# One wide transpose and four sends for the row maxima of an attention block

**Trace summary.** How to read it: one execution, slowest core, us unless ns; L and a number is a source line. 1 busy time by engine, 2 the same in 40 slices (tenths; PEclk the granted TensorE clock), 3 DMA queues, 4 the chain that set the end, 5 groups by cost and what they waited for, 6 DMA issues and landing times.

```text
span 93.9 us, 2962 instructions; the slowest of 8 cores (92.9 to 93.9 us)
## 1 busy us (share of the span) xinstructions
PE 84.8 (90%) x1144; PEld 47.5 (51%) x1144; DVE 69.4 (74%) x155; ACT 65.5 (70%) x126; POOL 50.2 (54%) x112
## 2 busy tenths in 40 slices
PE   3998995999999979979999999998999999999920
PEld 2787740564442757534425444443543474767820
DVE  4778751599999989989999999999992360522380
ACT  0677896437662749938949989979959999993400
POOL 7899985694048803733643834736516645362000
PEclk9999999999999999999999999999999999999999
DMA  1884034443424341423322100000000000030004
GB/s 36 228 202 120 0 83 96 100 88 69 104 58 104 72 87 41 105 59 88 89 63 66 23 7 4 0 7 4 0 14 0 0 4 7 0 112 7 0 0 112
DMA packets 7437, 5.30 MB, mean 56 GB/s; under 512 B 1536, under 2 KB 7168, under 8 KB 7424
## 3 DMA queue, kind: packets, MB, share of 16 engines
q1 hardware_dynamic: 6864, 4.59, 21.0%
q10 hardware_dynamic: 560, 0.52, 2.1%
HBM read 1.38 MB, written 0.52 MB: 20 GB/s over the span
## 4 chain that ended last, share of the span: by engine, by line
PE 48%; SPq 26%; DVE 13%; issue 4%; ACT 2%; DMA 2%; POOL 1%; DVEq 0%; POOLq 0%
SPq L278 24%; PE banks L743 16%; DVE rowmax L518 9%; PE banks L719 9%; PE banks L751 6%; PE banks L692 5%; PE banks L598 4%; PE banks L653 3%; PE banks L628 2%; SPq L287 2%; DMA stack<-mT_sb 2%; DVE mT_sb L536 2%; PE banks L670 1%; PE banks L639 1%; PE banks L647 1%
## 5 line engine op out<-in xcount | busy, mean ns | idle before, releaser
L417 ACT ACTIVATE probs<-banks 128x512 f32<-128x512 f32 x80 | 41.8, 610 | 8.1 <-PE banks L719 7.6
L518 DVE TENSOR_REDUCE rowmax<-banks 128x2 f32<-128x1024 f32 (+3 forms) x64 | 43.9, 742 | 1.1 <-PE banks L700 0.8
L374 POOL TENSOR_SCALAR_AFFINE_SELECT probs<-probs 128x256 f32<-128x256 f32 (+1 forms) x56 | 23.8, 439 | 25.3 <-ACT probs L417 25.2
L743 PE MATMUL banks<-probs,v_cols 128*32 128x256 f32 (+3 forms) x288 | 21.9, 410 | 0.0
L719 PE MATMUL banks<-stack 64*64 64x512 bf16 (+3 forms) x256 | 18.7, 304 | 1.3 <-DMA stack<-mT_sb 1.2
L692 PE MATMUL banks<-stack 64*64 64x64 bf16 (+7 forms) x256 | 15.8, 292 | 0.7 <-DVE rowmax L518 0.5
L692 PEld LDWEIGHTS banks<-stack 64*64 64x64 bf16 x256 | 6.8, 104 | 12.5 <-issue 5.7
L719 PEld LDWEIGHTS banks<-stack 64*64 64x64 bf16 x256 | 7.1, 105 | 10.1 <-ACT probs L417 3.5
L743 PEld LDWEIGHTS banks<-probs,v_cols 128*32 128x32 f32 x288 | 7.2, 108 | 6.0 <-issue 4.1
L700 PE MATMUL banks<-diag,ident_b 64*64 64x128 bf16 (+1 forms) x160 | 9.8, 206 | 0.0
L536 DVE STREAM_TRANSPOSE mT_sb<-max_parts 32x32 bf16<-32x32 bf16 x32 | 6.4, 200 | 3.6 <-POOL max_parts L236 3.1
(11 more groups left out here) (79 smaller groups left out, 85.9 us busy)
## 6 DMA issues: line engine op xcount, KB each, us to landing
stack<-parts SPq DMA_DIRECT2D x48, 64.0 KB, 2.1
x_nat<-in_x SPq DMA_DIRECT2D x1, 256.0 KB, 6.4
stack<-mT_sb SPq DMA_DIRECT2D x16, 4.0 KB
y<-y_sb SPq DMA_DIRECT2D x1, 256.0 KB, 3.6
y<-y_sb SPq DMA_DIRECT2D x2, 128.0 KB, 2.1
wg_int<-in_wg ACTq DMA_DIRECT2D x1, 192.0 KB, 4.7
wu_int<-in_wu ACTq DMA_DIRECT2D x1, 192.0 KB, 5.8
wd_int<-in_wd SPq DMA_DIRECT2D x1, 192.0 KB, 6.1
```

The lines of the kernel that those rows point to most:

```text
L374: nc.gpsimd.affine_select(out=part, in_=part, compare_op=ALU.is_ge, fill=0.0, base=0, pattern=[[0, part.shape[1]], [1, 128]], channel_mult ...
L417: nc.scalar.activation(probs[n % 2][:, i, :], bank[BANK["key", m][0]], ACT.Exp, scale=float(E) ** -0.5).then_inc(exp_done, 1)
L518: last = nc.vector.tensor_reduce(rowmax[:, n % 2, :, group], psum[:, first:first + 2, col:col + width], AXIS_X, ALU.max)
L743: last = mm(dst[32 * c:32 * c + 32, a:z], v_cols[b][:, j, f, sub, c, :], probs[n % 2][:, 2 * r + side, col:col + z - a], start=sub == 0 an ...
```

**Starting point.**

- three runs: 95.57, 102.58, 102.6 us
- profiled execution, time: 95.67 us
- its span, slowest core: 93.9 us
- PE busy: 84.8 us (90%)
- DVE busy: 69.4 us (74%)
- ACT busy: 65.5 us (70%)
- POOL busy: 50.2 us (54%)
- chain that ended last, by engine: PE 48%, SPq 26%, DVE 13%
- sends of maxima: 16 of 4 KB

**Task.**

```python
xn = _layernorm(x, axis=-1)                                  # x: (16, 512, 128) f32
q, k, v = (jnp.einsum('bld,dhe->blhe', xn, W) for W in (Wq, Wk, Wv))
a = jnp.einsum('bqhd,bkhd->bhqk', q, k) / Dh ** 0.5
a = softmax(where(tril, a, NEG_INF))
s = jnp.einsum('blhe,hed->bld', jnp.einsum('bhqk,bkhd->bqhd', a, v), Wout)
h = silu(xn @ wg.T) * (xn @ wu.T)
g = silu(h @ wd.T)
out = x + s * g
```

**Change tried.** The four transposes of 32 partitions that put all maxima into 32 partitions of `mT_sb` become one instruction over 128 partitions, which turns each 32 x 32 block in its own quadrant. Each quadrant now holds the maxima of 32 of the 64 query rows of one half of a group. So a quarter's maxima are sent by four transfers, one a quadrant, in pieces of 32 bf16 (64 bytes), where two transfers in pieces of 64 bf16 (128 bytes) were sent. The semaphore counts follow.

```diff
-        mT_sb = sb("mT_sb", [32, 2, 128], BF16)
+        mT_sb = sb("mT_sb", [128, 2, 32], BF16)
...
                 sp.wait_ge(flipped, n + 1)
-                for d in range(2):
-                    dst = bass.AP(stack[b], MAX_ROW * pitch + 2 * (2 * g + d) * L,
-                                  [[MAX_STEP * pitch, 4], [G, GROUPS], [1, G]])
-                    src = bass.AP(mT_sb, 128 * (n % 2) + G * d, [[256, 4 * GROUPS], [1, G]])
+                for quadrant in range(4):
+                    d, late = divmod(quadrant, 2)
+                    dst = bass.AP(stack[b], MAX_ROW * pitch + 2 * (2 * g + d) * L + 32 * late,
+                                  [[MAX_STEP * pitch, 4], [G, GROUPS], [1, 32]])
+                    src = bass.AP(mT_sb, 32 * quadrant * 64 + 32 * (n % 2), [[64, 4 * GROUPS], [1, 32]])
                     sp.dma_start(dst, src).then_inc(m_in[n % 2], 16)
...
                     dve.wait_ge(max_split, 2 * n + 2)
                     if n >= 2:
-                        dve.wait_ge(m_in[n % 2], 32 * (n // 2))
-                    for quad in range(0, 128, 32):
-                        last = nc.vector.transpose(mT_sb[:, n % 2, quad:quad + 32],
-                                                   max_parts[quad:quad + 32, n % 2].rearrange("p s a g -> p (s a g)"))
-                    last.then_inc(flipped, 1)
+                        dve.wait_ge(m_in[n % 2], 64 * (n // 2))
+                    nc.vector.transpose(mT_sb[:, n % 2, :], max_parts[:, n % 2].rearrange("p s a g -> p (s a g)")).then_inc(flipped, 1)
...
-                    pe.wait_ge(m_in[n % 2], 32 * (n // 2 + 1))
+                    pe.wait_ge(m_in[n % 2], 64 * (n // 2 + 1))
```

**After the run.** The kernel now needs 3.3% more time.

The kernel after takes 99.23 us (median of 5 runs, 98.39 to 100.16). The ratio to the kernel before is 1.033, with a 95% interval of 1.0274 to 1.0386: it is slower by some 3.2 us.

What follows compares the result with a forecast made beforehand. The prediction took SyncE's issue order as the bound, behind it VectorE and TensorE together. From 95.57 us, +4.8 us of send delays less 1.0 us given back made +3.8 us: 99.4 us, range 96.0 to 103.5.

Steps and rivals of the forecast that it cites:

- +3.8 us: Whole kernel: predicted net change, +4.8 us of send delays less 1.0 us given back, counted from 95.57 us.
- +4.8 us up to the fourth quarter's scores: SyncE's queue up to the fourth send: two added issues, 1.2 us a quarter, delay the scores by 4.8 us in all.
- The four waits that the prediction read: Weight loads of the scores: four waits for a landing, 3.4 us in all, read as each of the first four sends awaited.
- About 1 us given back: After the fourth send: shorter transposes return about 1 us, 0.5 of TensorE idle time and as much in waits around it.
- The other side: From 52 to 65 us: VectorE's row maxima pace TensorE, half of 4.8 us counts, about 93.2 us; chance of faster 0.09.
- The gain that was named there, 2.4 us: Whole kernel, if VectorE's row maxima pace TensorE: half of the 4.8 us of VectorE time counts, giving about 93.2 us.

**Why the kernel became slower, and where the prediction missed.**

**The main cause.** SyncE issues one transfer after another, at 0.52 to 0.64 us for most of them. The maxima of the first four quarters wait in that queue behind the pair transfers, and TensorE, whose order is fixed, waits for them. Two more issues a quarter lengthened each send from about 1.2 to 2.3 us. With four sends and the old transposes the kernel took 98.0 to 98.9 us against 95.5 to 96.0 us before; with the new transpose and two sends it took 94.3 to 94.8 us; with four sends only for the last four quarters, where SyncE has nothing else to issue, 95.8 to 96.0 us. With four sends only for the first four quarters, cores 0 to 3 took 95.7 to 96.5 us, where they had taken 92.9 to 93.6. TensorE's idle time for the maxima rose from 1.2 to 4.6 us on the slowest core, nearly the 3.3 us by which that core's span grew; over the eight cores it was 0 to 1.2 us before and 2.3 to 5.3 us after.

**Direction and time.** The forecast was 99.4 us; measured were 98.39 to 99.23 us, a ratio of 1.033. The forecast's +3.8 us were counted from the lowest time before, 95.57 us. Set against the median before, 102.42 us, the same 99.4 us would be a faster kernel, so the forecast can only be read as that difference. The +3.8 us lie near the measured change as a whole (+3.2 us), but that is in part luck, as the terms do not hold one by one.

**The step that failed: +4.8 us up to the fourth quarter's scores.** The prediction said that SyncE's issue order binds the kernel there, that each of the first four sends is waited for, and that four delays of 1.2 us therefore add up to 4.8 us. It was worked out from the slowest core alone. There, before the change, the chain from 30 to 50 us goes through SyncE's issuing (the shares of that stretch by line):

```profile
by line: SPq L278 36.0%; PE banks L743 17.4%; PE banks L719 13.8%; PE banks L692 11.6%; SPq L287 8.8%; DMA stack<-mT_sb 8.3%; issue 3.4%; PE banks L700 1.8%; SPq L275 0.1%
```

On the seven other cores VectorE's row maxima (`rowmax`) are 55 to 70% of it, as on core 0:

```profile
by line: DVE rowmax L518 70.0%; DVE mT_sb L536 10.6%; PE banks L647 5.3%; issue 4.9%; PE banks L692 4.9%; PE banks L653 4.3%; DVE g_out L565 3.4%; PE banks L700 0.8%; DVEq L513 0.1%
```

And from 50 to 66 us no send stands in the chain of any core, the slowest one included:

```profile
by line: DVE rowmax L518 55.1%; DVE mT_sb L536 9.4%; issue 9.1%; PE banks L692 8.7%; PE banks L743 8.5%; PE banks L719 8.3%; PE banks L700 1.2%
```

So the sends had slack on most cores, and the fourth had it on all. The four waits that the prediction read were those of weight loads, which overlap matmuls; the matmuls themselves waited twice on the slowest core, for 0.6 and 0.7 us, and never on cores 0, 3 and 7. With four sends a quarter SyncE became the bound. The profiled executions, all cores, give this (start of the fourth send, and the span less that start; the number behind the range is the median):

| kernel | fourth send starts, us | from there to the end, us |
|---|---|---|
| before | 49.4 to 50.9, 49.8 | 43.0 to 43.8, 43.6 |
| four sends, narrow transposes | 52.1 to 53.6, 52.6 | 43.4 to 43.8, 43.5 |
| after | 50.3 to 53.4, 51.7 | 43.1 to 44.8, 43.2 |
| wide transpose, two sends | 48.4 to 50.3, 49.5 | 42.3 to 42.9, 42.6 |

Three delays of 1.15 us before the fourth send should have made 3.4 us. With narrow transposes they made 2.9, and in the kernel after 1.9 (in the median). Part went into idle time that the slowest core does not show: before the change three other cores' SyncE stood 0.6 to 1.2 us idle ahead of the fourth send, waiting for the transposes, and three stood 0.6 to 1.1 us idle ahead of the first. The fourth delay, that of the fourth send's own added issues, does not show in the end at all: the rest of the kernel is 43.5 us long with four sends and 43.6 with two. TensorE's matmuls did wait 0.2 to 1.2 us for this send with four sends and narrow transposes, and not at all before; the rest made it up. That VectorE, which paced this stretch before, gets ahead on its row maxima in the meantime fits this, but was not tried by itself. So the term of 4.8 us was worth 1.9 to 2.9 us.

**About 1 us given back.** The forecast allowed 1.0 us for the shorter transposes after the fourth send. With two sends the rest of the kernel shrank from 43.6 to 42.6 us, which is that 1.0. With four sends the six cores at full clock took 43.1 to 43.5 us against 43.5 with narrow transposes, so only about 0.3 us came back there. The fourth send also started earlier (51.7 against 52.6 us in the median), where the prediction had allowed nothing. The first send already started 0.4 us earlier (29.8 against 30.2), and the first quarter's transposed maxima were ready some 0.6 us earlier, so that much fits the transposes. The other 0.5 us need not be theirs: single long issues, of which more below, took 0.4 us less between the first and the fourth send in that execution (1.6 against 2.1 us beyond the usual 0.6 us each, in the median). Whether that was chance is open.

**A term that was missing: the clock.** In the kernel after, two of the eight cores needed 44.4 and 44.8 us from the fourth send on, where the six others needed 43.1 to 43.5: 1.3 and 1.7 us more than the median of the six. TensorE's granted clock fell to half on them at the end of their wait for the third send. As the time is that of the slowest core, and one of these was the slowest, at 97.2 us against 96.6 us of the slowest of the others, this put about 0.6 us on the profiled execution's span. In the two other undisturbed executions, too, the slowest core had the lowest mean clock (97.5 us at 0.982, 96.7 us at 0.971), 0.6 and 0.4 us behind the next. With four sends and narrow transposes no core of the profiled execution lost its clock there. The oversized term and the missing one cancelled in part.

**The other side.** The way in which the kernel would have become faster was that VectorE's row maxima, not the sends, pace TensorE. Before the change this was so on seven of the eight cores from 30 us on and on all from 50 us, but only as long as the sends come early enough: the two added issues a quarter were more than their slack. Between 28 and 82 us VectorE waited 8.2 us for scores on the slowest core of the kernel after, where it had waited 0.8. The gain that was named there, 2.4 us, was 1.1 us with the new transpose and two sends (94.6 against 95.75 us in the mean), and none with four.

**What to carry to other kernels.**

Read the issue queue of transfers like an engine: where it has no idle time, each transfer costs its issue time, here 0.52 to 0.60 us in the median for 2, 4 and 64 KB alike, and a send that something waits for pays for all that were added before it. What an instruction saved on one engine gives can be lost several times over if its result leaves in a shape that takes more transfers; the same transfers cost next to nothing once the queue is free. Look at every core, and at the chain of the very stretch, before adding delays up: the slowest core has the least slack, and what binds it need not bind the others. A wait of a weight load is not yet a wait of the matmuls.

**What the runs showed of the hardware.**

The granted clock of TensorE fell on some cores and not on others that did nearly the same. On the slowest core of the kernel after, 1.41 of the 3 us from 47 to 50 us were busy; then the clock was down to a mean of 0.59 and 0.56 in two stretches of 2 us, and to 0.50 in each half microsecond from 50.5 to 53.5 us (stretch, length; busy time of PE, PEld, DVE, ACT, POOL; granted clock; DMA share; GB/s):

```profile
47.00:50.00 3.00, 1.41 (x22) 0.37 (x20) 3.00 (x5) 0.80 (x2) 1.65 (x5) 1.00 0.24 50
50.00:52.00 2.00, 1.58 (x10) 0.38 (x14) 0.29 (x2) 0.85 (x2) 0.00 (x0) 0.59 0.30 66
52.00:54.00 2.00, 2.00 (x36) 0.93 (x30) 0.35 (x1) 0.73 (x2) 0.41 (x1) 0.56 0.44 99
54.00:56.00 2.00, 1.87 (x56) 1.13 (x50) 1.59 (x4) 1.90 (x4) 0.76 (x2) 1.00 0.04 7
...
51.00:51.50 0.50, 0.50 (x10) 0.09 (x8) 0.00 (x0) 0.35 (x1) 0.00 (x0) 0.50 0.04 8
53.00:53.50 0.50, 0.50 (x16) 0.41 (x16) 0.00 (x0) 0.00 (x0) 0.00 (x0) 0.50 0.36 82
54.00:54.50 0.50, 0.50 (x21) 0.30 (x17) 0.50 (x2) 0.49 (x1) 0.00 (x0) 1.00 0.03 3
```

TensorE's timeline of that core, and then of a core that kept its clock (start us, us, what, count, idle time before):

```profile
50.42 1.06 PE L717 MATMUL banks<-stack 64*64 64x512 bf16 x6 [2.00 <-DMA stack<-mT_sb]
51.41 1.51 PE L741 MATMUL banks<-probs,v_cols 128*32 128x384 f32 x8
```

```profile
50.71 0.62 PE L717 MATMUL banks<-stack 64*64 64x512 bf16 x6 [1.53 <-DMA stack<-mT_sb]
51.26 0.85 PE L741 MATMUL banks<-probs,v_cols 128*32 128x384 f32 x8
```

After 2.00 us of idle time six matmuls took 1.06 us and the eight behind them 1.51 us; on the other core, after 1.53 us of idle time, the same ones took 0.62 and 0.85 us. The quotients, 0.62 / 1.06 = 0.58 and 0.85 / 1.51 = 0.56, fit the lower of the two levels, 1.2 against 2.4 GHz. On the second core whose clock fell, TensorE had been idle for 1.81 us, and busy for 1.22 us from 47 to 50. Two cores that kept their clock at 1.00 had been idle for 1.71 and 1.69 us, and busy for no more than 1.29 and 1.31 us in the same stretch. The Trainium skill, "TensorE: Matmul & The Clock Gate", Part 1, names these two levels as the two states of the clock gate; the trace agrees, with 0.50 and 1.00 in the half microseconds shown, and the means of 0.56 and 0.59 come from stretches that hold some of each. What decides on which core the clock falls was not tried. So a wait for a transfer can cost more than its length.

A second surprise is that single issues on SyncE took 1.0 to 2.3 us in place of 0.6, at changing places and in all kernels. In the kernel before each core had three to five of them from 13 us on. In the kernel after one core had none and started its fourth send first, at 50.25 us; the two with four and five started theirs last, at 53.37 and 53.17 us. So they seem to be much of the spread between cores that carry the same work. What they wait for was not found.
